# A rope add on another engine, one more step of lag in attention, and more load streams

**Profile.** How to read it: one execution, slowest core, us unless ns; L and a number is a source line. 1 busy time by engine, 2 the same in 40 slices (tenths; PEclk the granted TensorE clock), 3 DMA queues, 4 the chain that set the end, 5 groups by cost and what they waited for, 6 DMA issues and landing times.

```text
span 4836.2 us, 50266 instructions; the slowest of 8 cores (4806.6 to 4836.2 us)
## 1 busy us (share of the span) xinstructions
PE 3396.8 (70%) x17274; PEld 1094.7 (23%) x17343; DVE 1201.1 (25%) x2140; ACT 2452.0 (51%) x3083; POOL 607.1 (13%) x612
## 2 busy tenths in 40 slices
PE   0005777766665498889798888997988889943546
PEld 0002222222221122222222222222222222211222
DVE  3554333444434201010111010101110101012156
ACT  2221111111112297789787787887877878810020
POOL 0004544455543100000000000000000000000000
PEclk9998878888886687878788888998988989965768
DMA  6332222212211100100100001001000010044321
GB/s 153 131 130 84 78 77 78 76 58 74 75 70 45 43 1 1 35 1 1 35 1 27 9 1 35 1 1 36 1 27 10 1 35 1 1 123 110 99 36 70
DMA packets 208104, 225.71 MB, mean 47 GB/s; under 512 B 149858, under 2 KB 166370, under 8 KB 206836
## 3 DMA queue, kind: packets, MB, share of 16 engines
q1 hardware_dynamic: 182340, 170.05, 11.4%
q0 software_dynamic: 25520, 52.45, 3.7%
HBM read 191.00 MB, written 41.94 MB: 48 GB/s over the span
## 4 chain that ended last, share of the span: by engine, by line
PE 55%; DVE 16%; DMA 14%; POOL 6%; issue 5%; ACT 4%; DVEq 0%; SPq 0%; POOLq 0%; ACTq 0%
PE PA L691 14%; PE PA L711 13%; PE ASG L739 13%; PE SG L475 5%; DMA x<-xb 4%; DMA vbuf<-vscr 4%; POOL stage L391 3%; ACT PTb L758 3%; POOL t_b L387 3%; PE SG L446 3%; DMA vb<-vscr 2%; DMA kcb<-kscr 2%; DVE rd_s L776 2%; DVE rd_s L773 2%; DVE sh_b L380 2%
## 5 line engine op out<-in xcount | busy, mean ns | idle before, releaser
L758 ACT ACTIVATE PTb<-ASG,Mb_s 128x1024 bf16<-128x1024 f32 x2048 | 2106.0, 1271 | 506.4 <-PE ASG L748 470.4
L691 PE MATMUL PA<-PTb,vbuf 128*64 128x512 bf16 x2048 | 861.8, 421 | 145.8 <-DMA vbuf<-vscr 126.0
L739 PE MATMUL ASG<-Q_fm,kbuf 64*128 64x512 bf16 x2048 | 838.1, 409 | 63.5 <-DMA kbuf<-kscr 51.1
L701 PE MATMUL PB<-PTb,vbuf 128*64 128x512 bf16 x2048 | 862.0, 421 | 0.0
L748 PE MATMUL ASG<-Q_fm,kbuf 64*128 64x512 bf16 x2048 | 839.5, 410 | 0.0
L711 PE MATMUL PA<-PTb,ones_bf 128*1 128x512 bf16 x2048 | 807.8, 394 | 15.0 <-ACT PTb L758 15.0
L721 PE MATMUL PB<-PTb,ones_bf 128*1 128x512 bf16 x2048 | 808.6, 395 | 0.0
L773 DVE RECIPROCAL rd_s<-PA 1x512 f32<-1x512 f32 x32 | 107.3, 3352 | 2257.2 <-PE PB L701 2257.2
L492 ACT CAST vstage<-SG 128x512 bf16<-128x512 f32 x128 | 68.7, 589 | 841.4 <-PE SG L475 791.5
L345 PE MATMUL PTX<-idn_s,xlnb 128*128 128x128 bf16 x640 | 68.2, 254 | 470.1 <-DVE xlnb L331 427.2
L691 PEld LDWEIGHTS PA<-PTb,vbuf 128*64 128x64 bf16 x2048 | 220.1, 107 | 650.3 <-issue 650.3
(11 more groups left out here) (173 smaller groups left out, 2784.3 us busy)
## 6 DMA issues: line engine op xcount, KB each, us to landing
x<-xb SPq DMA_DIRECT2D x128, 512.0 KB, 4.3
x<-xs SPq DMA_DIRECT2D x32, 512.0 KB, 3.8
kscr<-stage POOLq DMA_DIRECT2D x128, 128.0 KB, 2.1
vscr<-vstage POOLq DMA_DIRECT2D x128, 128.0 KB, 2.3
kbuf<-kscr SPq DMA_DIRECT2D x8, 2048.0 KB, 8.2
vbuf<-vscr SPq DMA_DIRECT2D x64, 256.0 KB, 2.8
vb<-vscr SPq DMA_DIRECT2D x64, 256.0 KB, 3.1
kcb<-kscr SPq DMA_DIRECT2D x16, 1024.0 KB, 5.5
```

Of the source, the lines that this page charges most:

```text
L691: e.matmul(PA[0:64, :], vbuf[:, kt2 * 128:kt2 * 128 + 64], PTb[jt % 4][:, 0:512], start=first, stop=last, tile_position=(0, 0)),
L701: e.matmul(PB[64:128, :], vbuf[:, kt2 * 128 + 64:(kt2 + 1) * 128], PTb[jt % 4][:, 512:1024], start=first, stop=last, tile_position=(0, 64)),
L739: e.matmul(sg[:, 0:512], kbuf[0:64, kt * 128:(kt + 1) * 128], Q_fm[0:64, hp * d.TPC + qc * 512: hp * d.TPC + (qc + 1) * 512], start=True, ...
L758: e.activation(out=PTb[it % 4][:], in_=sg[:], func=AF.Exp, bias=Mb_s[:, midx:midx + 1], scale=LAM),
```

**Starting point.**

| what | us |
|---|---|
| median of 3 runs (4816.52 to 4818.91) | 4818.9 |
| the profiled execution | 4837.89 |
| its span on the slowest core, core 4 | 4836.2 |
| busy: TensorE matmuls, ScalarE | 3396.8, 2452.0 |
| busy: VectorE, GpSimd | 1201.1, 607.1 |

**Computes.**

```python
# x: (2, 8192, 1024), 16 heads of 64; E = 8 experts, R = 64
qkv = (layernorm(x) @ w_qkv).reshape(B, L, 3, H, D).transpose(2, 0, 3, 1, 4)
q, k, v = rope(qkv[0]), rope(qkv[1]), qkv[2]
attn = softmax(einsum('bhqd,bhkd->bhqk', q, k) * D ** -0.5)
o = einsum('bhqk,bhkd->bhqd', attn, v).transpose(0, 2, 1, 3).reshape(B, L, C)
x = x + o @ w_proj + b_proj
y = layernorm(x)
gates = softmax(top-2 of y[:, 0, :] @ Wr.T)      # from the first token alone
mid = einsum('blh,erh->belr', y, A)
x = x + y + einsum('be,belr,ehr->blh', gates, mid, Bw)
```

**Patch.** The add that ends a rope block runs on VectorE instead of GpSimd. In attention the value and row-sum matmuls of an iteration are issued three iterations after its scores, where it was two, with three sets left for the end of a pass. In the first-token stage the value loads are dealt to four streams, where it was two, and the key loads to two, where it was one.

```diff
                 st8["t2_free"][pz] = ot2
-                ost = P.add("g", lambda e, pz=pz: e.tensor_tensor(
+                ost = P.add("v", lambda e, pz=pz: e.tensor_tensor(
                     out=stage[pz][:], in0=t1_b[pz][:], in1=t2_b[pz][:],
                     op=ALU.add),
                     deps=[ot1, ot2] + st8["stage_readers"][pz])
...
                         if kt == 0:
                             flush_evac()
-                        if kt > 1:
-                            last_O = emit_od(it - 2, hp, qc)
+                        if kt > 2:
+                            last_O = emit_od(it - 3, hp, qc)
                         it += 1
+                    last_O = emit_od(it - 3, hp, qc)
                     last_O = emit_od(it - 2, hp, qc)
                     last_O = emit_od(it - 1, hp, qc)
...
                         deps=[vo_lasts[0], vo_lasts[1],
                               att_t, att_v, att_s],
-                        stream=f"vs{j8 % 2}")
+                        stream=f"vs{j8 % 4}")
...
                     deps=[ko_lasts[0], ko_lasts[1], att_t, att_v, att_s]
-                    + (os0[-2:-1] or []), stream="kc")
+                    + (os0[-2:-1] or []), stream=f"kc{ktc % 2}")
...
                             deps=[o0prev[hp % 2], vo_lasts[0], vo_lasts[1]],
-                            stream=f"vs{j8 % 2}")
+                            stream=f"vs{j8 % 4}")
```

**Forecast.** It took VectorE's rope loop to bound the projections, ScalarE attention once a pass runs, and transfers the first-token stage. 4819 - 110 - 40 - 30 = 4639 us; predicted 4640 us, range 4585 to 4705.

**After the run.** Run time went down by 3.2%.

The changed kernel takes 4663.0 us (median of 10 runs, 4654.5 to 4701.2) against 4818.4 us (10 runs, 4815.0 to 4832.5): a ratio of 0.9682, 95% interval 0.966 to 0.9705. The forecast was 4640 us in a range of 4585 to 4705. In some executions the cores of one die have a lower granted clock and take longer, by up to 1.8% over the runs of one kernel, and in the profiled execution of the kernel before this holds for cores 4 to 7 (0.836 to 0.839, against 0.847 to 0.851), so its stages are given for cores 0 to 3 as well.

A forecast was written before the change was run, and what follows sets the result against it.

The forecast's parts named there:

- The rope block was VectorE's loop: Projections: a rope block runs as one loop on VectorE, 5.2 us in all, including a 2.35 us wait for GpSimd; TensorE waits.
- the gain per block: Rope block in the projections: about 0.77 us go per block once the add is on VectorE.
- the row of an independent product: Rope block: the moved add was priced at 0.66 us, like the product of the same shape.
- 110 were forecast: Projections: 144 rope blocks at 0.77 us each take 110 us off the path.
- the last block of a key group hides behind the value matmuls: Projections: each of 16 key groups hides its last block, leaving 7 x 16 key and 32 query blocks on the path.
- GpSimd would be free: Projections: with the add on VectorE, GpSimd is free except for issuing stores; no size was given.
- one more step of lag: Attention pass starts: a score product goes ahead of the first value product, saving about 1.3 us in 32 passes, 40 us.
- the steady pace: Attention: ScalarE is the bound, 60 exponentials in 60.55 us without a gap; steady iterations stay as they are.
- The strongest rival: Attention: 2,048 exponentials each wait 0.1 us for the fourth probability buffer, 205 us, giving 4885 us; chance of slower 0.03.
- 24 us for the values: First-token stage: 64 value loads take about 107 us at 68% busy engines; full engines would save 34, 24 counted.
- The key loads: First-token stage: 16 key loads take 91 us at 62% busy engines; they still wait for two buffers, so 6 us saved.

**Why the prediction was right, and where its sizes were off.**

The kernel became 3.2% faster because three waits became shorter, each in a stage of its own. The largest part, 85 to 89 us of 155, is the moved add: with it alone the projections took 1184.7 us, against 1271 with the add left on GpSimd, and nothing else changed length. The parts add up: alone they shorten their stages by 87, 47 and 22 us, 156 in all, and together the kernel by 155. The ratios of the parts alone, 0.9814, 0.9921 and 0.9935, make 3.3% against 3.2, but their intervals are 0.5 to 0.9 points wide to either side.

**The rope block was VectorE's loop, as said.** The forecast was that the block of 5.2 us loses GpSimd's second operation and a crossing between engines and gains an add on VectorE. The block fell to 4.64 us and the projections with it. The mis-sized term is the gain per block, forecast at 0.77 us (its own figures, 2.35 - 0.95 - 0.66, make 0.74) and measured at 0.54. The step that failed was to price the add by the row of an independent product, 0.66 us. In the chain it costs 0.79: its own 0.69 us, and 0.10 until the square that depends on it starts. The wait ahead of it was 1.01 us and not 0.95. At 144 blocks that gives 78 us where 110 were forecast. In the sums over all blocks it is 0.55 us for a key block and 0.62 to 0.65 for a query block, 83 us; the last few of the 85 to 89 lie in the steps from one key group to the next, whose sum differs by 10 us and more between the cores of one execution. That these steps gained 4 to 6 us at most fits the forecast that the last block of a key group hides behind the value matmuls, but the spread is too wide to show it. The Trainium skill's page VectorE: DVE Perf Modes gives (N + 151) / 0.96 ns for an fp32 add of two tensors, in its section The TRN2 errata, which is 691 ns for 512 columns; the trace agrees, with 692 ns for the moved add itself.

**An unstated condition held: GpSimd has nothing to run while VectorE adds.** The prediction said only that GpSimd would be free. When an add that nobody waits for was put back on GpSimd behind its product, VectorE's add stretched from 0.69 to 1.56 us and the projections from 1187 to 1303 us, longer than before the change. In the six blocks of that run in which VectorE's add started first, it kept its 0.69 us and GpSimd's took 1.33 to 1.55 instead of 1.04: one of the two waits for the other. So the move pays because the chain's two operations on GpSimd became one and nothing took the free place; engine time on GpSimd beside that add isn't free.

**Attention: the mechanism was right, and so was nearly all of the size.** The forecast was that one more step of lag lets a third score product go ahead of the first value product, which waits for the evacuation, and gives 1.3 us in each of 32 passes. A pass that neither begins nor ends a pair of heads fell from 76.8 to 75.4 us in the mean, by 1.37, and the steady pace of 1.01 us per exponential stayed. What the sum lacked is small: two passes around the start of a pair of heads gained 3.2 us (170.0 to 166.8 with the lag alone) instead of 2 x 1.37, so about 0.45 more for each of 7 starts. There ScalarE's waits fell in the mean from 7.4 to 6.7 us for the keys and from 16.4 to 15.4 for the values. The program gives a reason, which no run tests by itself: the key load waits for the last scores of the pair before, and with the longer lag these stand one set of value products further ahead in TensorE's queue; and one more exponential, 1.0 us, runs before the wait for the values. 32 x 1.37 + 7 x 0.45 = 47 us, as measured with the lag alone (2595 to 2548 us). The complete change gave 43 us against cores 0 to 3 of the kernel before and 49 against all eight.

**The strongest rival did not appear.** It was a wait of 0.1 us per exponential, because all four probability buffers are in use. By the order of the program the score product of an iteration stands behind the value products of four iterations back in TensorE's queue anyway, so the exponential finds that buffer free; the pace of 1.01 us per exponential shows it.

**First token: 22 us where 30 were forecast.** With the load streams changed alone the stage fell by the same 22 us (to 223.6). The forecast of 24 us for the values took 64 value loads at 107 us, and counted most of the 34 us that full transfer engines would save on them. The mis-sized term starts with that 107: 16 of the 64 loads are issued ahead of the key loads, and the 48 later ones took 85 us, at 0.65 busy engines and 148 GB/s, so full engines would save 30. On four streams they took 69 us, 16 less, at 0.83 busy engines and 183 GB/s; the engines did not become full, and a busy engine moved a little less (148 / 0.65 = 228 and 183 / 0.83 = 220 GB/s). The streams no longer hold the rest: the queue's waits for an earlier load fell from 72.8 to 7.7 us. But the instructions that issue these 48 loads now fill 51 of the 61 us over which they spread, 0.94 us each in the median where it was 0.36. So the queue is busy with issuing for five sixths of that time; why its instructions take longer with more loads in flight stays open. The key loads gained 4 to 6 us, as forecast: they took 7.4 us each instead of 5.5 with two in flight, and the queue then waited for one of the two buffers.

**What to carry to other kernels.**

Where two engines hand a short chain back and forth, price an operation that you move by the distance between the starts of dependent operations, not by its duration, and then ask whether the engine you took it from will run something at that moment that holds it up, as GpSimd's add did here when both read SBUF. In a pipeline whose end is drained and evacuated, look for idle time at the starts of passes and of loads, since a step more of lag changes nothing in the steady part. Several loads in flight help until something else is the limit, here the buffers for the keys; a wait that is gone may only have changed its name, so look where the queue's time goes next.

**What the runs showed that had not been expected.**

A VectorE add with both inputs in SBUF took 1.56 instead of 0.69 us while a GpSimd add ran for 1.04 us, although VectorE had started within 0.03 us of it. Where VectorE started first by as little, it was GpSimd's add that took 1.55 us, and VectorE's next operation, a square of another buffer, took 1.07 instead of 0.43. The cost of what was meant as free work on an idle engine was 116 us in 160 blocks. And the instruction that issues a load took 0.94 us in the median, with four streams, where it took 0.36 with two.
